# Idle-time matmuls on TensorE in the attention's lead and in the last layer norm of a macaron block

### What does this kernel compute?

```python
def reference(...):                      # x: (4, 1024, 512) f32, D = 512, hidden 2048
    x = x + 0.5 * ffn(layernorm(x))      # ternary weights, silu(gate) * up, rms norm, projection
    x = x + attention(layernorm(x))      # 32 query heads, 8 key heads of 16, rotary, softmax over 1024 keys
    x = x + 0.5 * ffn(layernorm(x))      # the same weights
    return x
```

### Which lines change?

A helper `keep_warm` issues matmuls (bf16, 128x128 by 128x512, first weights of `wt`) whose results nobody reads. It is called with 3 matmuls behind each of the last 15 maxima of the lead, into the PSUM tile of the weighted sums, which is not yet in use there; ahead of the first of these calls TensorE waits until ScalarE has copied the last swapped queries out of that tile. In the last layer norm it is called with 16, 7, 9 and 2 matmuls ahead of the wait for each of the four normalised subtiles, into the tile that the turn then fills, and with 5 behind the last turn.

```diff
+WARM = 3
+WARM_TURNS = (16, 7, 9, 2)
...
+        idle_ps = out_ps
...
+            def keep_warm(ps, count):
+
+                for _ in range(count):
+                    nc.tensor.matmul(ps[:], wt[:, 0, 0, :], wt[:, 1].rearrange("p c n -> p (c n)"), start=True, stop=True)
...
                 if DC + m < len(query_parts):
                     query_part(*query_parts[DC + m])
+                else:
+                    if DC + m == len(query_parts):
+                        pe.wait_ge(projections.swap_copied, len(last_jobs))
+                    keep_warm(idle_ps, WARM)
                 if m == MU:
                     turn_maxima(0)
...
             for s in range(SUB):
+                keep_warm(turn_ps[s], WARM_TURNS[s])
                 pe.wait_ge(normed, s + 1)
                 for c in range(DC):
                     last = nc.tensor.transpose(turn_ps[s][:, subtile(c)], xn[:, s, subtile(c)], ident)
                 last.then_inc(turned, 1)
+            keep_warm(proj_ps[0], 5)
```

More of the change, by code:

```diff
@@ L1221, with attention @@
 OUT_DMAS = 2
-def attention(nc, projections, heads, anchor, k, v, ones_set, rows, xn, xt_hi, xt_lo, w_o_t, b_o, ident):
+WARM = 3
+WARM_TURNS = (16, 7, 9, 2)
+def attention(nc, wt, projections, heads, anchor, k, v, ones_set, rows, xn, xt_hi, xt_lo, w_o_t, b_o, ident):
     with ExitStack() as ctx:
@@ L1688, in macaron @@
                             late, early, scratch, projections, heads, w_in, load_other_tables, v, ones_set)
-            attention(nc, projections, heads, anchor, k, v, ones_set, rows, normed_own, xt_hi, xt_lo, w_o_t,
+            attention(nc, wt, projections, heads, anchor, k, v, ones_set, rows, normed_own, xt_hi, xt_lo, w_o_t,
                       b_o, ident)
```

### Where does the old version spend its time?

One profiled execution on the slowest core, in us unless ns is written; L12 is line 12 of the kernel. 1 busy time (PEld: TensorE's weight loads), 2 busy tenths in 40 slices (PEclk: granted clock), 3 DMA queues, 4 the chain that ended last, 5 costly groups with the idle time before them and its releaser, 6 DMA issues. The chain is left out here.

```text
span 590.0 us, 8680 instructions; the slowest of 8 cores (575.4 to 590.0 us)
## 1 busy us (share of the span) xinstructions
PE 526.2 (89%) x3158; PEld 205.8 (35%) x3158; DVE 409.6 (69%) x720; ACT 325.4 (55%) x599; POOL 74.1 (13%) x91
## 2 busy tenths in 40 slices
PE   1498888998989999997989999999989995999997
PEld 0243334434434455572211222222222232444443
DVE  2998899999999755332488899999996027222223
ACT  4568758768765302111115899989978732333331
POOL 0500000000000021112225100010011011122222
PEclk9989899999999999998555899999999997899999
DMA  7322234222300100006330300000000000000001
GB/s 226 115 71 71 73 114 164 85 72 71 91 19 0 37 0 1 28 27 122 67 102 25 103 20 19 19 2 19 19 19 4 18 19 0 1 0 1 0 2 71
DMA packets 17898, 28.28 MB, mean 48 GB/s; under 512 B 2232, under 2 KB 6712, under 8 KB 17852
## 3 DMA queue, kind: packets, MB, share of 16 engines
q1 hardware_dynamic: 17856, 27.73, 16.4%
HBM read 22.15 MB, written 3.41 MB: 43 GB/s over the span
## 5 line engine op out<-in xcount | busy, mean ns | idle before, releaser
L1576 DVE TENSOR_REDUCE at_neg_max<-at_max_ps 128x1 f32<-128x1024 f32 x128 | 148.3, 1215 | 26.1 <-PE at_max_ps L1376 25.7
L1558 ACT ACTIVATE at_probs<-at_score_ps 128x512 f32<-128x512 f32 x256 | 138.9, 596 | 24.8 <-PE at_score_ps L1392 20.6
L1376 PE MATMUL at_max_ps<-scratch,at_q 48*128 48x512 f16 x256 | 89.2, 435 | 8.6 <-DVE at_neg_max L1576 6.0
L1392 PE MATMUL at_score_ps<-at_q,scratch 50*128 50x512 f16 x256 | 83.3, 397 | 0.9 <-DMA at_q<-at_max_parts 0.7
L1401 PE MATMUL at_out_ps<-at_probs,v 128*32 128x256 f32 x1024 | 82.1, 400 | 0.7 <-ACT at_probs L1558 0.4
L938 PE MATMUL f_up_ps<-late,wt 128*128 128x512 f16 x256 | 60.5, 379 | 6.3 <-DVE scratch L621 6.3
L938 PE MATMUL f_gate_ps<-late,wt 128*128 128x512 f16 x256 | 63.8, 394 | 1.4 <-DVE late L610 0.7
L1115 DVE SCALAR_TENSOR_TENSOR f_h<-f_up_ps,hr_factor,f_gate 128x512 f32<-128x512 f32 x16 | 12.0, 751 | 47.5 <-PE f_up_ps L1166 47.5
L912 PE MATMUL f_total_ps<-early,f_group 128*128 128x512 bf16 x48 | 19.6, 409 | 23.7 <-ACT early L796 18.7
L1401 PEld LDWEIGHTS at_out_ps<-at_probs,v 128*32 128x32 f32 x1024 | 21.4, 109 | 52.2 <-issue 26.8
L938 PEld LDWEIGHTS f_up_ps<-late,wt 128*128 128x128 bf16 x256 | 24.3, 98 | 39.4 <-issue 12.8
(11 more groups left out here) (160 smaller groups left out, 746.4 us busy)
## 6 DMA issues: line engine op xcount, KB each, us to landing
early<-units SPq DMA_DIRECT2D x48, 256.0 KB, 2.6
rows<-x SPq DMA_DIRECT2D x2, 1024.0 KB, 11.2
w_qkv<-w_qkv_t SPq DMA_DIRECT2D x1, 1536.0 KB, 8.6
q_rows<-late SPq DMA_DIRECT2D x12, 128.0 KB
at_q<-q_rows SPq DMA_DIRECT2D x8, 192.0 KB, 3.5
scratch<-k_rows SPq DMA_DIRECT2D x2, 672.0 KB, 11.0
late<-w_o_t SPq DMA_DIRECT2D x1, 1024.0 KB, 6.8
late<-at_out SPq DMA_DIRECT2D x8, 128.0 KB, 2.7
```

The lines of the kernel that those rows point to most:

```text
L1376: done = nc.tensor.matmul(max_ps[m % 2][:, half * QB:(half + 1) * QB], q[held, n, j // SLOTS, c * P:(c + 1) * P], k[held, n, half * QB:(ha ...
L1392: nc.tensor.matmul(score_bank((n, unit))[:], k[held, n, kc * P:(kc + 1) * P], q[held, n, j // SLOTS, :], start=True, stop=True, tile_posit ...
L1558: nc.scalar.activation(probs[:, kc % PBUF, ORDER[i], :], score_bank((n, unit))[:], ACT.Exp, scale=HD ** -0.5).then_inc(exps, 1)
L1576: nc.vector.tensor_reduce(neg_max[:, n % 2, column:column + 1], max_ps[m % 2][:], AX.X, ALU.max, negate=True).then_inc(maxed, 1)
```

### How fast was the old version?

| | us |
|---|---|
| median of 3 runs (lowest to highest) | 591.5 (589.11 to 591.8) |
| the profiled execution | 591.74 |
| its span on the slowest core, core 0 | 590.0 |
| spans of the cores | 575.4 (core 1), the others 586.6 to 590.0 |

### Faster or slower?

Slower: a run takes 1.5% more time than it did.

The kernel became slower: 599.43 us (median of 6 runs) against 591.06 us, a ratio of 1.0146 with a 95% interval of 1.0117 to 1.0175.

A forecast was written before the change was run, and what follows sets the result against it. VectorE was taken to set the pace in the lead, half-clock TensorE behind it. Net gains of about 1 us (lead) and 2.1 us (last layer norm) summed to 3.1 us, giving 588.3 us, range 584.3 to 592.0.

The forecast's parts named there:

- how soon the clock rises: Lead: the clock rises in 4 to 6 us, within which two to three maxima fall, a loss of 2.4 to 3.4 us.
- The price of a slow maximum: Lead at half clock: three idle matmuls add 1.3 us to 1.08, so a maximum takes about 2.4 us instead of 1.18.
- The sum of the prediction: Whole kernel: about 1 us net from the lead and 2.1 from the last layer norm, 3.1 us, giving 588.3 us.
- The gain behind the lead: Behind the lead: VectorE's idle 2.39 and 1.49 us, 3.9 in all, can go if the clock rises during the lead.
- The layer norm: Last layer norm into second layer: 2.5 us gained, about 0.9 lost to late start, some 0.5 given back; net 2.1 us.
- The way to slower that the prediction named: Lead: gaps between idle matmuls keep the clock low, 15 maxima lose 1.2 us each, 18 us, about 607 us; slower's chance 0.14.

### Why was the prediction wrong?

**The main cause.** The idle matmuls in the lead (the 22 maxima ahead of the first scores) are on the critical path as long as the clock is at half, and there it stays low far longer than forecast. A maximum is two TensorE matmuls of 512 columns on 48 rows, whose result VectorE reduces; before the change VectorE set the pace with one every 1.18 us. With three idle matmuls behind each, the slowest core took 2.36 us for each of ten maxima, and the way from the eighth maximum to the first scores grew from 17.6 to 30.2 us. With the lead's idle matmuls taken out and those of the layer norm kept, the kernel took 588.8 to 590.3 us against 590.9 and 591.9 us before; with the lead's alone it took 607.8 us in one execution and 599.8 in another.

**The step that failed: how soon the clock rises.** The prediction took the rise from the start of the second layer, where back-to-back matmuls on 128 rows brought the clock back in some 6 us, allowed 4 to 6 us for it (its rows show the 6), and so two to three slow maxima in the lead. There were ten, 23.7 us of them. The stream in the lead is another one: it mixes three idle matmuls on 128 rows with the two of a maximum on 48 rows. Two runs separate what counts. A gapless burst of 20 matmuls on 48 rows ahead of the lead's idle matmuls, 8.7 us of a TensorE that the profile shows as full, left the clock at 0.50 on all seven cores that entered so, and a core that entered at full clock fell to half at its end. The same burst on 128 rows raised it on all seven cores that entered at 0.50. In a third run, a switch to 48 rows and back after every three idle matmuls, for two matmuls of 16 columns only, did not prevent the rise. So TensorE shown as full was not enough here: what the lead's stream has beyond those that raised the clock are, by elimination, its long matmuls on 48 rows. The Trainium skill, "TensorE: Matmul & The Clock Gate", Part 1, says that the gate follows how busy TensorE has been recently. The trace agrees for 128 rows (0.96 in the stretch in which the burst ended) and differs for 48, where 5.00 of 5 us busy stood beside 0.50; there the measurement decides.

The trace of the kernel before already held the warning. Ahead of the eighth maximum TensorE mixes maxima with f32 matmuls on 128 rows, and on the slowest core it stood full at 0.50 there as well (the second figure is TensorE's busy time in 5 us, the third from the end the granted clock):

```profile
285.00:290.00 5.00, 5.00 (x8) 1.12 (x6) 2.45 (x2) 0.00 (x0) 0.00 (x0) 0.50 0.11 30
```

All seven cores that had fallen to half stayed there from 280 to 295 us, although the f32 matmuls take 2.0 of every 2.97 us of this stretch; what in them did not raise the clock was not separated.

**The price of a slow maximum was right.** The prediction had 2.4 us for one at half clock; 2.36 was measured. Ten of them lost 11.9 us (23.73 us against 11.8), which was to be 2.4 to 3.4. The sum of the prediction is also 0.1 us off (591.5 less 3.1 is 588.4), which changes nothing.

**A loss at full clock was missed.** The prediction charged nothing once the clock is up. But three idle matmuls and a maximum take TensorE 1.29 us at full clock, and VectorE needs 1.18 for a maximum, so TensorE sets the pace there too. On the slowest core that is some 0.5 us for the last five maxima; on the cores that went through the lead at full clock it took 19.65 us, 2.1 to 2.6 more than the 17.1 to 17.6 of before.

**The gain behind the lead was smaller.** The prediction counted all 3.9 us of VectorE's gaps in the first scores as the price of the low clock. On the slowest cores the way from the first scores to the first projection behind the attention became 2.69 us shorter (164.34 to 161.65). On a core of the same execution whose clock stood at 1.00 throughout it took 161.22 us, 3.12 less than before, and VectorE had a gap of 2.02 us there all the same:

```profile
326.50 4.62 DVE L1592 TENSOR_REDUCE at_neg_max<-at_max_ps 128x1 f32<-128x1024 f32 x4 [2.02 <-PE at_max_ps L1381]
```

So not all of VectorE's gaps were the clock's. On the slowest core the clock also fell once more under the first scores (0.73 in the stretch from 330 to 335 us); by the difference of the two cores this cost some 0.4 us, an estimate.

**The layer norm came out as forecast.** The prediction had a net gain of 2.1 us: 2.5 from the second layer's start at full clock, 0.9 lost to late turns, 0.5 given back by faster turns. Measured on the slowest cores: 2.83 us gained (6.28 to 3.45 for the first 16 matmuls), and 0.53 lost between the first projection and the second layer (VectorE's remainder began 0.98 late, and 0.45 of it came back), net 2.3. On a core whose first 16 matmuls had taken 4.90 us before, the net is 0.9.

**The way to slower that the prediction named** had the clock staying low with 1.2 us lost on each of 15 maxima, for 607 us. It had the price and the mechanism of the loss right and blamed the gaps between the matmuls for the low clock; the run with the switches shows that gaps of this kind did not keep it low. That extreme was met once, on a core of the run with the lead's idle matmuls alone (35.6 us to the first scores).

**What stays open.** Why the clock returned after two slow maxima on one core and after ten on another in the same execution is not shown; the runs only show that the stream of the lead makes the rise uncertain. Nor is it shown why the mixture of maxima and idle matmuls held the clock on the four cores that entered the lead at full clock and was so slow to raise it on the others.

### What carries over to other kernels?

Idle matmuls are free only where TensorE waits anyway at both clock levels: in the lead three of them took 0.82 us at full clock and 1.46 at half, so price the loop at half clock before adding them, and ask what happens if the clock does not rise. The low clock cost nothing in the lead, which VectorE bound, and filling it made TensorE the bottleneck; in the layer norm, where TensorE truly waited and a dense stage followed, the same device gained 2.3 us on the slowest core. Work on a part of the array's rows shows as busy in the profile but did not hold the clock here: read the granted clock of the stretch, not the busy share. And look for where the clock is lost first: in the kernel before, the one core that kept full clock behind the wait for keys and queries reached the eighth maximum 11.0 us ahead of the slowest (285.47 against 296.44 us), more than this change aimed at. Idle matmuls in that wait were not run.

### What did the runs show of the hardware that was not expected?

- 20 matmuls of 512 columns on 48 rows, back to back, did not hold the clock of the one core that met them at 1.00: the clock was at 0.50 at their end (4.54 us for the 20, then 1.46 us for the next three of 128 rows, which take 0.82 at full clock).
- A stream that the windows show as 5.00 of 5 us busy stayed at 0.50 from 296.46 to about 319 us on one core; with the lead's idle matmuls alone one core stayed there for all 15 maxima.
- Within one execution of the same program, with the same amount of work on each core, the cores that entered the lead at full clock spanned 575.9 to 577.4 us and those that entered at half 586.0 to 596.6. Of the 20.7 us between the extremes, 9.8 lie ahead of the eighth maximum and 10.5 between it and the first scores.
